# An attention and mixture-of-experts layer: both score passes on padded 64-row tiles, with the maxima's turn, the bias store and the late pairs rearranged

## The edit

Seven things change. (1) The tiles of query and key rows are padded: rows 32 to 61 of each 64-row half hold 0 in the queries and 1 in the keys, so `scores` contracts over 62 rows and `key_scores` over 64, with the maxima in the last two. The padding is written by GpSimd and VectorE at the start. (2) `m2` gets 32 columns, of which 30 are zero, and `turn_max` and `copy_max` handle 32 rows. (3) `turn_max` moves from in front of `key_scores` to behind `weigh`, and to one step earlier. (4) The first head's bias is stored to DRAM alone, and the other heads' after the first load. (5) In steps from 38 on each pair of `scores` is issued twice into the same banks, and only the second signals. (6) The schedule of the experts' units changes. (7) In VectorE's loop the products of units come ahead of the gates.

```diff
+    KP = HP * HP * HD
+    RPART = KP // HP
+    MROWS = 32
+    KC = KP + MROWS - MPART
+    KB = KP + MROWS
...
-    T_LAG, E_LAG, PV_LAG, MAX_AT = 7, 9, 11, 6
+    T_LAG, E_LAG, PV_LAG, MAX_AT = 7, 9, 11, 5
...
-    FIRST = [(-1, -1, -1, -1, -1, 3, 5), (-1, -1, -1, -1, -1, 4, 5), (0, 0, 1, 1, 1, 4, 6)]
-    LATER = [(k, 1, 1, 1, 2, 3, 5) for k in (2, 4, 6, 8, 11, 14, 16, 19, 22, 24, 27, 30, 32)]
+    FIRST = [(-1, -1, -1, -1, -1, 3, 5), (-1, -1, -1, -1, -1, 4, 5), (0, 0, 1, 1, 2, 4, 6)]
+    LATER = [(k, 1, 0, 0 if k % QT == 0 else 1, 2, 3, 5) for k in (2, 4, 6, 8, 10, 12, 14, 18, 20, 24, 26, 30, 32)]
...
+    TWICE_FROM = DOWN_AT[-1] + 1
...
-        m2 = sb("m2", [P, MPART, QT], BF16)
+        m2 = sb("m2", [P, MROWS, QT], BF16)
...
-                sp.dma_start(bias_dram.rearrange("h (n c) -> n h c", c=512), bias_h[:, :]).then_inc(s_bst, 16)
+                sp.dma_start(bias_dram[0, :].rearrange("(n c) -> n c", c=512), bias_h[0:RB * HCOL:HCOL, :]).then_inc(s_bst0, 16)
...
+                for n in range(RB):
+                    store_bias(n)
...
+                nc.gpsimd.memset(qs[:, 1:, :].bitcast(F32), 0.0).then_inc(s_kp, 1)
...
-                nc.gpsimd.memset(ks[KC:KB, :, :].bitcast(F32), 1.0).then_inc(s_kp, 1)
-                pool.wait_ge(s_kp, 1)
-                nc.gpsimd.memset(ks[HALF + KC:HALF + KB, :, :].bitcast(F32), 1.0).then_inc(s_kp, 1)
-                pool.wait_ge(s_kp, 2)
+                nc.gpsimd.memset(ks[:, 1:, :].bitcast(F32), 1.0).then_inc(s_kp, 1)
+                nc.gpsimd.memset(m2[:, :, :], 0.0).then_inc(s_mz, 1)
...
+                nc.vector.memset(qs[:, 0, :].bitcast(F32), 0.0).then_inc(s_kp0, 1)
+                nc.vector.memset(ks[:, 0, :].bitcast(F32), 1.0).then_inc(s_kp0, 1)
...
+                    for u in units(TIMES_AT, k):
+                        times_up(u)
                     for u in units(SILU_AT, k):
                         gate_sigmoid(u)
-                    for u in units(TIMES_AT, k):
-                        times_up(u)
...
                         rows = slice(n * HALF, n * HALF + KC)
-                        nc.tensor.matmul(ps[:, n, :], qs[rows, h % ROWS, t * P:(t + 1) * P], ks[rows, h % ROWS, :],
-                                         start=True, stop=True).then_inc(s_s, 1)
+                        mm = nc.tensor.matmul(ps[:, n, :], qs[rows, h % ROWS, t * P:(t + 1) * P], ks[rows, h % ROWS, :],
+                                              start=True, stop=True)
+                        if k < TWICE_FROM:
+                            mm.then_inc(s_s, 1)
+                    if k >= TWICE_FROM:
+                        for n in range(2):
+                            rows = slice(n * HALF, n * HALF + KC)
+                            nc.tensor.matmul(ps[:, n, :], qs[rows, h % ROWS, t * P:(t + 1) * P], ks[rows, h % ROWS, :],
+                                             start=True, stop=True).then_inc(s_s, 1)
...
-                        at = g * HALF + KC
+                        at = g * HALF + KP
                         for t in range(QT):
-                            mm = nc.tensor.matmul(ps[at:at + MPART, B_MAX, t * P:(t + 1) * P], m2[:, :, t], ident_b[:, :],
+                            mm = nc.tensor.matmul(ps[at:at + MROWS, B_MAX, t * P:(t + 1) * P], m2[:, :, t], ident_b[:, :],
...
-                    if (h := head_at(k, MAX_AT)) is not None:
-                        turn_max(h, k)
                     if is_step(k - T_LAG):
                         key_scores(k - T_LAG)
...
+                    if (h := head_at(k, MAX_AT)) is not None:
+                        turn_max(h, k)
```

More of the change, by code:

```diff
@@ L38, in fused_layer @@
     HP = 2
-    KC = HP * HP * HD
-    RPART = KC // HP
-    KB = KC + MPART
+    KP = HP * HP * HD
[3 more added lines that the diff above has]
+    KB = KP + MROWS
     HALF = P // 2
@@ L68, in fused_layer @@
     PATTERN_END = [(V, G_), (V, G_), (V, G_), (V, G_)]
-    FIRST = [(-1, -1, -1, -1, -1, 3, 5), (-1, -1, -1, -1, -1, 4, 5), (0, 0, 1, 1, 1, 4, 6)]
-    LATER = [(k, 1, 1, 1, 2, 3, 5) for k in (2, 4, 6, 8, 11, 14, 16, 19, 22, 24, 27, 30, 32)]
+    FIRST = [(-1, -1, -1, -1, -1, 3, 5), (-1, -1, -1, -1, -1, 4, 5), (0, 0, 1, 1, 2, 4, 6)]
+    LATER = [(k, 1, 0, 0 if k % QT == 0 else 1, 2, 3, 5) for k in (2, 4, 6, 8, 10, 12, 14, 18, 20, 24, 26, 30, 32)]
     GATE_AT, UP_AT, TANH_AT, SILU_AT, TIMES_AT, WEIGHT_AT, DOWN_AT = zip(
         *FIRST, *((k, *(k + lag for lag in lags)) for k, *lags in LATER))
-    HIGH_AT = [None, None, 2, 5, 11, 15, 20, 25]
-    SPLIT_AT = [None, None, 3, 6, 12, 16, 21, 26]
+    HIGH_AT = [None, None, 2, 5, 9, 15, 21, 26]
+    SPLIT_AT = [None, None, 3, 6, 10, 16, 22, 27]
     DRAIN_AT = STEPS
@@ L226, in fused_layer @@
         s_vz = sem("v_ones_ready")
-        s_kp = sem("key_ones_written")
+        s_kp = sem("row_padding_written")
+        s_kp0 = sem("first_row_padding_written")
+        s_mz = sem("max_parts_zeroed")
         s_cz = sem("comb_rows_zeroed")
@@ L266, in fused_layer @@
         s_bc = sem("bias_copied")
+        s_bst0 = sem("first_bias_stored")
         s_bst = sem("bias_stored")
@@ L352, in load_bias, with store_bias @@
                     sp.dma_start(bias[:, h % BIAS_BUF, :], src).then_inc(s_bl[h % BIAS_BUF], 16)
+                def store_bias(n):
+                    rows = slice(n * HCOL + 1, n * HCOL + H)
+                    sp.dma_start(bias_dram[1:H, n * 512:(n + 1) * 512], bias_h[rows, :]).then_inc(s_bst, 16)
                 def load_w1(i):
@@ L367, in _ @@
                 sp.wait_ge(s_bc, 1)
-                sp.dma_start(bias_dram.rearrange("h (n c) -> n h c", c=512), bias_h[:, :]).then_inc(s_bst, 16)
+                sp.dma_start(bias_dram[0, :].rearrange("(n c) -> n c", c=512), bias_h[0:RB * HCOL:HCOL, :]).then_inc(s_bst0, 16)
                 sp.wait_ge(s_p2, 1)
-                for g in range(2):
-                    load_q_rows(sp, 0, g)
-                sp.wait_ge(s_bst, 16)
+                sp.wait_ge(s_kp0, 2)
+                load_q_rows(sp, 0, 0)
+                sp.wait_ge(s_bst0, 16)
                 load_bias(0)
+                load_q_rows(sp, 0, 1)
+                for n in range(RB):
+                    store_bias(n)
                 sp.wait_ge(s_p2, 3)
+                sp.wait_ge(s_kp, 2)
                 load_rows(1)
+                sp.wait_ge(s_bst, 16 * RB)
                 sp.dma_start(w2s[:, :, :, :], w2T).then_inc(s_w2, 16)
@@ L422, in split_max @@
                         pool.wait_ge(s_mt, h)
-                    nc.gpsimd.tensor_copy(m2[:, 0, :], nm).then_inc(s_mp, 1)
+                    else:
+                        pool.wait_ge(s_mz, 1)
+                    nc.gpsimd.tensor_copy(m2[:, MROWS - 2, :], nm).then_inc(s_mp, 1)
                     pool.wait_ge(s_mp, SPLIT * h + 1)
-                    nc.gpsimd.tensor_tensor(m2[:, 1, :], nm, m2[:, 0, :], ALU.subtract).then_inc(s_mp, 1)
+                    nc.gpsimd.tensor_tensor(m2[:, MROWS - 1, :], nm, m2[:, MROWS - 2, :], ALU.subtract).then_inc(s_mp, 1)
                 def add(i):
@@ L475, in _ @@
                 w1_rest(0)
-                pool.wait_ge(s_wl, 1)
-                nc.gpsimd.memset(ks[KC:KB, :, :].bitcast(F32), 1.0).then_inc(s_kp, 1)
-                pool.wait_ge(s_kp, 1)
-                nc.gpsimd.memset(ks[HALF + KC:HALF + KB, :, :].bitcast(F32), 1.0).then_inc(s_kp, 1)
-                pool.wait_ge(s_kp, 2)
+                nc.gpsimd.memset(ks[:, 1:, :].bitcast(F32), 1.0).then_inc(s_kp, 1)
+                nc.gpsimd.memset(m2[:, :, :], 0.0).then_inc(s_mz, 1)
                 w1_rest(1)
@@ L696, in copy_max @@
                     for g in range(2):
-                        at = slice(g * HALF + KC, g * HALF + KB)
+                        at = slice(g * HALF + KP, g * HALF + KB)
                         nc.scalar.copy(qs[at, h % ROWS, :], ps[at, B_MAX, :]).then_inc(s_mc, 1)
@@ L726, in _ @@
                 act.wait_ge(s_p2, 2)
+                act.wait_ge(s_kp0, 2)
                 load_k_rows(act, 0, 1)
@@ L870, in key_scores @@
                     if k == 0:
-                        pe.wait_ge(s_kp, 2)
                         pe.wait_ge(s_ca, E)
```

## The program it belongs to

```python
def _L0_attn_ref(x, w_in, w_gate, b_gate, amplitudes, sharpness, offsets):   # H = 16 heads of HD = 8
    proj = x @ w_in
    k, v, q = jnp.split(proj, 3, axis=-1)
    q, k, v = (heads(q), heads(k), heads(v))
    scores = jnp.einsum('bhqd,bhkd->bhqk', q, k) * scale
    scores = scores + _tisa_bias(amplitudes, sharpness, offsets, s)[None]    # depends on key - query
    weights = jax.nn.softmax(scores, axis=-1)
    attn = jnp.einsum('bhqk,bhkd->bhqd', weights, v)
    gated = attn.transpose(0, 2, 1, 3).reshape(b, s, d) @ w_gate + b_gate
    a, g = jnp.split(gated, 2, axis=-1)
    return a * jax.nn.sigmoid(g)

def _L0_ffn_ref(hidden_states, w1, w2, router_w):                            # 8 experts, the top 2 of each token
    probs = jax.nn.softmax(x @ router_w.T, axis=-1)
    ...
    h = jnp.einsum('td,eid->tei', x, w1)
    y = h[..., INTER:] * jax.nn.silu(h[..., :INTER])
    out = jnp.einsum('tei,ehi,te->th', y, w2, combine)

xn = _layernorm(x)                                                           # x is (4, 1024, 128)
x = x + _L0_attn_ref(xn, ...) + _L0_ffn_ref(xn, ...)
```

## The kernel as it stood

| | |
|---|---|
| median of 3 runs | 279.06 us (278.93 to 283.91) |
| the profiled execution, its own time | 278.61 us |
| its span, slowest core | 276.8 us |
| TensorE busy | 248.5 us, 90% |
| VectorE busy | 160.3 us, 58% |
| ScalarE busy | 153.9 us, 56% |
| GpSimd busy | 132.3 us, 48% |
| mean granted TensorE clock, 8 cores | 0.671 to 0.698 of full speed |
| chain that ended last | TensorE 70%, ScalarE 7%, DMA 7%, issue 7%, VectorE 5% |
| VectorE's bias adds of the second pass (line 565) | 63 of 688 ns |

### One profiled run, no edit

How to read it: one execution, slowest core, us unless ns; L and a number is a source line. 1 busy time by engine, 2 the same in 40 slices (tenths; PEclk the granted TensorE clock), 3 DMA queues, 4 the chain that set the end, 5 groups by cost and what they waited for, 6 DMA issues and landing times.

```text
span 276.8 us, 4897 instructions; the slowest of 8 cores (271.8 to 276.8 us)
## 1 busy us (share of the span) xinstructions
PE 248.5 (90%) x1689; PEld 117.9 (43%) x1689; DVE 160.3 (58%) x432; ACT 153.9 (56%) x228; POOL 132.3 (48%) x151
## 2 busy tenths in 40 slices
PE   5896897999797998979989799999898988989995
PEld 4272544443443434534344333444343443434455
DVE  4556656786657353573636654565675657666523
ACT  6933254476746527564374653656647475667611
POOL 5972055679565736368163571535354362631000
PEclk9999759988868565685657755555555555555577
DMA  7215578416331403114041130414132320000001
GB/s 183 81 37 148 170 183 274 131 23 117 98 111 21 124 0 76 66 25 120 0 82 64 27 117 15 128 23 121 29 115 46 101 104 2 0 2 0 2 0 38
DMA packets 7634, 20.80 MB, mean 75 GB/s; under 512 B 1879, under 2 KB 2395, under 8 KB 7483
## 3 DMA queue, kind: packets, MB, share of 16 engines
q1 hardware_dynamic: 7259, 20.33, 27.4%
q10 hardware_dynamic: 352, 0.18, 0.5%
HBM read 15.85 MB, written 0.46 MB: 59 GB/s over the span
## 4 chain that ended last, share of the span: by engine, by line
PE 70%; ACT 7%; DMA 7%; issue 7%; DVE 5%; SPq 3%; ACTq 0%; DVEq 0%
PE ps L903 19%; PE ps L885 16%; PE ps L865 10%; PE ps L832 8%; PE ps L811 4%; ACT qs L698 4%; DMA bias<-bias_rel 4%; PE ps L916 2%; PE ps L813 2%; PE ps L812 2%; DMA bias_rel<-bias_h 2%; PE ps L930 2%; DVE biased_s L547 2%; ACT pT L680 2%; SPq L305 1%
## 5 line engine op out<-in xcount | busy, mean ns | idle before, releaser
L547 DVE CUSTOM_DVE_ANT_0 biased_s<-ps,bias 128x512 f32<-128x512 f32 x128 | 83.3, 688 | 84.0 <-PE ps L865 79.7
L435 POOL TENSOR_TENSOR z<-st,bias 128x512 f32<-128x512 f32 x65 | 82.6, 1277 | 93.8 <-ACT st L705 91.6
L712 ACT ACTIVATE pT<-z 128x1024 f32<-128x1024 f32 x64 | 67.6, 1062 | 1.1 <-DVE z L565 1.1
L705 ACT COPY st<-ps 128x512 f32<-128x512 f32 x65 | 37.3, 588 | 43.3 <-PE ps L885 43.0
L885 PE MATMUL ps<-qs,ks 34*128 34x512 f32 x128 | 52.3, 710 | 9.2 <-ACT qs L698 8.8
L903 PE MATMUL ps<-pT,vu 128*9 128x128 f32 x1024 | 60.1, 378 | 0.2 <-ACT oT L690 0.2
L865 PE MATMUL ps<-ks,qs 32*128 32x512 f32 x128 | 45.2, 675 | 3.6 <-DMA qs<-parts_q 2.6
L565 DVE TENSOR_TENSOR z<-ps,bias 128x512 f32<-128x512 f32 x63 | 42.7, 688 | 9.1 <-PE ps L885 8.9
L903 PEld LDWEIGHTS ps<-pT,vu 128*9 128x9 f32 x1024 | 27.1, 110 | 30.1 <-issue 22.7
L885 PEld LDWEIGHTS ps<-qs,ks 34*128 34x128 f32 x128 | 19.5, 256 | 34.6 <-ACT qs L698 14.2
L865 PEld LDWEIGHTS ps<-ks,qs 32*128 32x128 f32 x128 | 16.7, 244 | 41.0 <-issue 32.1
(11 more groups left out here) (116 smaller groups left out, 185.7 us busy)
## 6 DMA issues: line engine op xcount, KB each, us to landing
bias<-bias_rel SPq DMA_DIRECT2D x16, 704.0 KB, 4.4
w1n<-w1T SPq DMA_DIRECT2D x4, 512.0 KB, 5.8
qs<-parts_q SPq DMA_DIRECT2D x64, 32.0 KB
ks<-parts_k SPq DMA_DIRECT2D x60, 32.0 KB
w2s<-w2T SPq DMA_DIRECT2D x1, 1024.0 KB, 6.3
comb_all<-x_k SPq DMA_DIRECT2D x2, 256.0 KB, 3.2
x_own<-x_q SPq DMA_DIRECT2D x1, 256.0 KB, 6.7
result_dram<-y SPq DMA_DIRECT2D x2, 128.0 KB, 1.7
```

The costliest lines, as they stand in the source:

```text
L435: nc.gpsimd.tensor_tensor(z[:, k % Z_BUF, n, :], st[:, at % ST_BUF, :], bias[:, (k // QT) % BIAS_BUF, off:off + Q], ALU.add).then_inc(s_ga, 1)
L547: nc.vector.tensor_tensor_reduce(biased_s[:, n, :], ps[:, n, :], bias[:, h % BIAS_BUF, off:off + 512], -1.0, HIGHEST, ALU.add, ALU.min, ne ...
L705: nc.scalar.copy(st[:, at % ST_BUF, :], ps[:, key_bank(i // 2) + i % 2, :]).then_inc(s_mvd, 1)
L712: nc.scalar.activation(pT[:, k % PT_BUF, :, :], z[:, k % Z_BUF, :, :], ACT.Exp).then_inc(s_e, 1)
```

## Forecast, written ahead of the run

The prediction took TensorE at half clock as the bound. Savings of 19, 5, 3 and 1 us less 4 us of costs gave minus 24 us, cut to minus 19 us: 260 us, range 246 to 281 us.

## Measured

New time over old: 0.820, so faster.

The changed kernel takes 229.19 us (median; 226.89 to 229.55), the kernel before 281.12 us in the same comparison. The ratio is 0.820, with a 95% interval of 0.811 to 0.829, so the time is 18% less. Some executions of a kernel last up to some 3% longer, with a lower granted clock on some cores; the medians include them and the ratios leave them out, so a ratio is not quite the quotient of two medians. The profiled execution of after spans 227.4 us. The mean granted clock of the cores is 0.937 to 0.962, where it was 0.671 to 0.698.

The account below looks back on a forecast made before the run.

Parts of the forecast that it names:

- the main mechanism: On TensorE, dense streams over 128 rows seem to lift the clock and pairs on 32-row tiles little; padding fills the rows.
- the sum's term for the earlier stage: The stage before the late steps, already at clocks of 0.6 to 0.8: 5 us saved through clock and mode.
- the doubled pairs: Issuing each late pair twice fills TensorE further; if the clock stays at half, 26 second pairs add 12 us.
- the earlier turn of the maxima: Takes away part of the 8.8 us score products waited on copies, and of such waits of gates: 3 us saved.
- The late stretch: Some 30 late attention steps fall from 3.0 us to about 2.35 us each, 19 us saved.
- The limit that was named: VectorE in the late steps: three tiles of 0.69 us a step, 2.06 us, would be the next limit after TensorE.
- The discount for doubt: The total saving on the profiled scale, 24 us, was cut to 19 us because the clock's answer was uncertain.
- The single mode: In each attention step the second pair need not wait for the first to empty: 0.1 us a step saved.
- a cost of 4 us: Padding writes and VectorE's delay by the doubled pair, 7 to 9 us, counted half exposed where the clock is up.
- The first head's bias: Storing the first head's bias to DRAM alone: 1 us saved.

## Looking back

### Why the prediction missed

The forecast was 260 us, between 246 and 281; measured were 229.19 us. The direction held, and so did the main mechanism, that filled rows bring TensorE's clock back. The step that failed is the sum's term for the earlier stage: 5 us were allowed and 21.2 us measured. Smaller misses stand beside it, and the doubled pairs and the earlier turn of the maxima did not bring what was said of them.

**The main cause: filled rows bring the clock back.** With the padding alone the kernel before went from 282.0 to 240.8 us, and its mean granted clock from 0.67 to 0.70 up to 0.83 to 0.87. Taken the other way, the changed kernel with 33 and 35 rows in place of 62 and 64 took 256.35 us instead of 229.19. The tiles, the mode, the order, the schedule and the number of products were the same in that test. A busy TensorE did not lift the clock. With the rows left out it was busy for 30.00 of 30 us at 0.50, and with them filled, the rest equal, it ran at 1.00 in the same window. The Trainium skill says in "TensorE: Matmul & The Clock Gate", section "What's actually happening", that the clock is throttled by default and that activity releases it. These runs agree only if a product on few rows is less activity than one on many, since the busy share that stayed at 0.50 was 30.00 of 30 us.

**The step that failed: the earlier stage.** It was given 5 us for clock and mode, since its clock was already 0.6 to 0.8. Steps 0 to 37 in fact fell from 139.2 to 118.0 us, by 21.2 us. I took a mean of 0.60 or 0.64 for a clock that was mostly up; it is a mixture of stretches at 0.50 with stretches at 1.00. The windows of the kernel before and two shorter slices out of them show it (busy us of TensorE, its weight loads, VectorE, ScalarE, GpSimd, then the clock):

```profile
90.00:120.00 30.00, 28.02 (x174) 12.92 (x178) 15.19 (x40) 15.04 (x23) 16.74 (x17) 0.64 0.22 61
120.00:150.00 30.00, 27.25 (x165) 12.20 (x153) 14.20 (x38) 16.30 (x25) 15.75 (x16) 0.60 0.26 67
150.00:180.00 30.00, 28.00 (x208) 11.66 (x207) 17.70 (x48) 16.89 (x26) 14.82 (x16) 0.60 0.26 67
```

```profile
110.40:113.80 3.40, 3.40 (x23) 1.69 (x23) 2.25 (x6) 1.54 (x2) 2.25 (x4) 0.50 0.45 169
...
117.20:120.60 3.40, 3.01 (x37) 1.62 (x33) 3.40 (x9) 1.29 (x3) 2.51 (x2) 1.00 0.00 0
```

TensorE was busy for over 90% of each long window. If such a window holds only the two levels, a mean clock c means that a share 2(1 - c) of it ran at half speed, which is 0.72 to 0.80 here. So each had most of the loss of the last stretch in it. The last of the three runs on into the late steps, which begin at 168.2 us.

What brought the 21.2 us is not one thing. The padding alone took these steps to 117.0 us, as far as the whole change did. But the changed kernel with 33 and 35 rows took them to 120.9 us, without the filled rows. Its single mode, order and schedule reach nearly the same place by another way, so the two gains overlap and cannot be added.

**The late stretch was sized nearly right, in part by luck.** Some 30 late steps were to fall from 3.0 to 2.35 us each, 19 us in all. Only 26 steps lie behind step 37, and over the first 25 of them the time fell from 79.8 to 57.2 us, from 3.19 to 2.29 us each, or 22.6 us. The gain of a step was set too low and the number of steps too high. The limit that was named, VectorE's three tiles of 0.69 us, is what stands next: it is busy 26.7 of 30 us.

**The discount for doubt was the second miss.** A saving of 24 us was cut to 19 because the clock's answer was uncertain. A number of the likeliest case should not carry that; it belongs in the range.

**The single mode was priced at 0.1 us a step.** Measured at one clock it is 0.13 us, an estimated 8 us in 64 steps at the half clock. The kernel before on 64-row tiles, with 33 and 35 rows in use, took 4.3% less time, about 12 us with an interval from 6.5 to 17 us. The mode may thus be worth more than its direct price; part of the gain went with a higher clock, 0.70 to 0.73 on the mean in place of 0.67 to 0.70. The Trainium skill has the rule in "TensorEngine Tiling (Array Packing)", section "Key Properties": a change of the tiling mode drains TensorE. The starts of the two passes agree with it: at the half clock they lay 0.59 us apart where both passes were in one mode and 0.72 us apart where they were not.

**The doubled late pairs were counted as filling TensorE further, and as part of a cost of 4 us.** Neither shows in the time. With them taken out of the changed kernel the time is 231.4 us, inside the noise, though the clock of its slowest core after 150 us is 0.92 to 0.94 in place of 1.00. On the kernel before, without filled rows, they made it 1.7% slower and left the clock at 0.50. The writes of the padding, the other part of that cost, did not delay the start: with the padding alone step 0 begins at 29.1 us, against 29.0 us without.

**The earlier turn of the maxima was to give 3 us.** With the padding and the turn, but the old schedule of gates, the kernel took 240.7 us, no less than with the padding alone. The waits for the copied maxima, 16.5 us with the padding alone, became 9.8 us of waits for a gate's bank and 6.3 us for moves out of PSUM.

**The first head's bias was to give 1 us.** Averaged over the eight cores, step 0 begins at 26.3 to 26.7 us in the three kernels that store it alone and at 29.3 to 30.0 us in the five that do not. That is some 3 us, but the store was not run apart from the schedule and the order.

**What stays open.** From the padding with the earlier turn, 240.7 us, to the changed kernel with single pairs, 231.4 us, there are 9 us. Three edits lie between: the schedule of units, VectorE's order of them and the bias store. They were not run apart. From step 38 on TensorE is given the same work in both, and still the slowest cores take 63.1 us for steps 38 to 62 in one and 57.2 us in the other. The edits need not be the cause of that, since the kernel with the padding and the turn shows both outcomes at once. Its cores 5 to 7 take 57.5 to 58.1 us and the other five 62.1 to 64.9 us. Here is its window from 150 to 180 us on core 2, the slowest, and on core 5:

```profile
150.00:180.00 30.00, 27.00 (x264) 13.40 (x256) 23.75 (x68) 22.35 (x34) 16.08 (x19) 0.75 0.38 99
150.00:180.00 30.00, 27.04 (x304) 13.65 (x302) 26.20 (x75) 23.83 (x37) 17.96 (x22) 0.94 0.41 112
```

Core 2 came in at a clock of 1.00 (from 120 to 150 us) and core 5 at 0.89, so it is not the clock at which the stretch is entered either. Why some cores keep the clock there and others lose it was not tested.

### What to carry to other kernels

Read the granted clock of each stretch before its busy share. Ask of a mean between 0.5 and 1.0 how much of the time was spent at half speed, and do not take it for a clock that is nearly up. Where small contractions stand at half clock on a busy TensorE, try padding their rows with zeros against ones. Leaving these rows idle cost a tenth of this kernel's time, and filling them cost no more than writes at the start that delayed nothing. When an operation that shares a bank is moved, look at who else uses the bank, or the wait may only change its name.

### What the runs showed of the hardware

Rows that add nothing to the result can raise the clock: zeros against ones were enough. On one and the same tiling, going from 33 and 35 to 62 and 64 rows took the kernel before from 266.1 to 240.8 us, and its clock between 90 and 120 us from 0.73 to 0.89.

Repeating a product without filling its rows did not: TensorE was busy for 29.5 of 30 us at 0.50. Filled and at full clock, the repeated pair of 512 columns held the queue for 0.23 us; unfilled at the half clock, with a change of mode behind it, for 0.55 us.

Nor did the loss of the filled rows show everywhere. In the changed kernel with 33 and 35 rows the clock was 0.93 between 90 and 120 us, where gates and ups on 128 rows lie between the steps. It was 0.50 once they had ended. Such work between the steps is not enough by itself: the kernel before with 33 and 35 rows, which has it too, was at 0.73 between 90 and 120 us.
